# A row-wise scale-and-add kernel: VectorE's program as one loop, and the store queued ahead of the second half of X

### What does this kernel compute?

```python
# r_initial, r_X: (16384, 2048) f32; alphas: (2048, 1); bias: (2048,)
scale = X @ alphas
return initial * scale + X + bias
```

### What was edited?

VectorE's loop over passes begins at pass 0, with no unrolled first pass, and there is a semaphore for each half and row where there was one count for all dot products and one for the shifts of each engine. The bias is copied in four pieces of 512 columns, each as soon as its bank is spread; VectorE and GpSimd wait for all four. On SyncE the store of tile n - 1 is issued ahead of X of tile n's second half; in the last two tiles it stays behind it.

```diff
-        dots_done = sem("dots_done")
-        shifts_done = sem("shifts_done")
-        pool_shifts_done = sem("pool_shifts_done")
+        dotted = [[sem(f"dotted{h}_{r}") for r in range(HALF_ROWS)] for h in range(HALVES)]
+        shifted = [[sem(f"shifted{h}_{r}") for r in range(HALF_ROWS)] for h in range(HALVES)]
         mixes_done = sem("mixes_done")
...
             wait_mixes(0, 0)
             load_x(1, 0)
             wait_mixes(0, 1)
+            store(0, 0)
             load_x(1, 1)
-            store(0, 0)
-            with sp.Fori(1, PASSES) as k:
+            def first_loads(n, k, s):
+                wait_mixes(k * SLOTS + (s - 1), 0)
+                load_x(n, 0)
+                sp.wait_ge(stored[s], k * DMA_DONE)
+                load_init(n, s)
+                wait_mixes(k * SLOTS + (s - 1), 1)
+            with sp.Fori(1, PASSES - 1) as k:
                 for s in range(SLOTS):
                     n = k * SLOTS + s
-                    wait_mixes(k * SLOTS + (s - 1), 0)
-                    load_x(n, 0)
-                    sp.wait_ge(stored[s], k * DMA_DONE)
-                    load_init(n, s)
-                    wait_mixes(k * SLOTS + (s - 1), 1)
+                    first_loads(n, k, s)
+                    store(k * SLOTS + (s - 1), (s - 1) % SLOTS)
                     load_x(n, 1)
-                    store(k * SLOTS + (s - 1), (s - 1) % SLOTS)
+            for n in range(TILES - SLOTS, TILES):
+                first_loads(n, n // SLOTS, n % SLOTS)
+                load_x(n, 1)
+                store(n - 1, (n - 1) % SLOTS)
             for first, after in LAST_PIECES:
...
             nc.vector.memset(ones[:], 1.0).then_inc(ones_ready, 1)
             dve.wait_ge(alphas_spread, BANKS)
-            dve.wait_ge(bias_ready, 1)
-            for s in range(SLOTS):
-                for h in range(HALVES):
-                    dots_and_shifts(s, h, first=s == 0 and h == 0)
-                    mixes(s, 0, s, h)
-            with dve.Fori(1, PASSES) as k:
+            dve.wait_ge(bias_ready, BANKS)
+            with dve.Fori(0, PASSES) as k:
                 for s in range(SLOTS):
+                    tiles = k * SLOTS + (s + 1)
+                    loads = k * (SLOTS * DMA_DONE) + (s + 1) * DMA_DONE
                     for h in range(HALVES):
-                        dots_and_shifts(k * SLOTS + s, h)
-                        mixes(k * SLOTS + s, k, s, h)
+                        dve.wait_ge(x_loaded[h], loads)
+                        for i, r in enumerate(ROW_ORDER):
+                            if i:
+                                dve.wait_ge(dotted[h][ROW_ORDER[i - 1]], tiles)
+                            nc.vector.tensor_tensor_reduce(
+                                out=products[:], in0=x_halves[:, h, r], in1=alphas_all[:], scale=1.0,
+                                scalar=0.0, op0=ALU.mult, op1=ALU.add,
+                                accum_out=scales[:, h, r:r + 1]).then_inc(dotted[h][r], 1)
+                        for r in range(DVE_SHIFTS):
+                            nc.vector.tensor_tensor(x_halves[:, h, r], x_halves[:, h, r], bias_all[:],
+                                                    ALU.add).then_inc(shifted[h][r], 1)
+                        dve.wait_ge(dotted[h][ROW_ORDER[-1]], tiles)
+                        dve.wait_ge(shifted[h][DVE_SHIFTS - 1], tiles)
+                        if h == 0:
+                            dve.wait_ge(init_loaded[s], k * DMA_DONE + DMA_DONE)
+                        for r in range(HALF_ROWS):
+                            if r == DVE_SHIFTS:
+                                dve.wait_ge(shifted[h][HALF_ROWS - 1], tiles)
+                            row = init_tiles[:, s, h * HALF_ROWS + r]
+                            nc.vector.scalar_tensor_tensor(
+                                out=row, in0=row, scalar=scales[:, h, r:r + 1], in1=x_halves[:, h, r],
+                                op0=ALU.mult, op1=ALU.add).then_inc(mixes_done, 1)
         @block.gpsimd
         def _(pool):
-            def shifts(n, h):
-                for i in range(POOL_SHIFTS):
-                    r = ROW_ORDER[i]
-                    pool.wait_ge(dots_done, n * ROWS + (h * HALF_ROWS + i + 1))
-                    nc.gpsimd.tensor_tensor(x_halves[:, h, r], x_halves[:, h, r], bias_all[:],
-                                            ALU.add).then_inc(pool_shifts_done, 1)
-            pool.wait_ge(bias_ready, 1)
+            pool.wait_ge(bias_ready, BANKS)
             with pool.Fori(0, TILES) as n:
+                tiles = n + 1
                 for h in range(HALVES):
-                    shifts(n, h)
+                    for r in ROW_ORDER[:POOL_SHIFTS]:
+                        pool.wait_ge(dotted[h][r], tiles)
+                        nc.gpsimd.tensor_tensor(x_halves[:, h, r], x_halves[:, h, r], bias_all[:],
+                                                ALU.add).then_inc(shifted[h][r], 1)
         @block.scalar
...
-            act.wait_ge(bias_spread, BANKS)
-            nc.scalar.copy(bias_all[:], products[:]).then_inc(bias_ready, 1)
+            for b in range(BANKS):
+                act.wait_ge(bias_spread, b + 1)
+                nc.scalar.copy(bias_all[:, b * BANK:(b + 1) * BANK],
+                               products[:, b * BANK:(b + 1) * BANK]).then_inc(bias_ready, 1)
```

More of the change, by code:

```diff
@@ L151, in _ @@
         def _(dve):
[L152 to L186, removed]
```

### Where does the old version spend its time?

The page is one execution under the profiler, slowest core; times in us unless marked ns, Lnnn a source line. Parts: engine busy times, 40 slices in busy tenths (PEclk is TensorE's granted clock), DMA queues, the critical chain, the costliest instruction groups (busy, mean ns, idle before and its releaser), DMA issues.

```text
span 937.7 us, 1180 instructions
## 1 busy us (share of the span) xinstructions
PE 14.0 (1%) x16; PEld 5.1 (1%) x16; DVE 792.9 (85%) x449; ACT 3.1 (0%) x2; POOL 287.2 (31%) x68
## 2 busy tenths in 40 slices
PE   5000000000000000000000000000000000000000
PEld 2000000000000000000000000000000000000000
DVE  1999999988897888979889698896988979889793
ACT  1000000000000000000000000000000000000000
POOL 0333333331233312333123332133321333213330
DMA  9999999999999999999999999999999999999998
GB/s 403 447 414 400 439 448 415 435 445 436 417 428 442 425 447 447 407 435 456 417 433 426 432 439 447 431 418 433 454 417 442 442 411 445 442 422 432 428 433 351
DMA packets 9539, 402.68 MB, mean 429 GB/s; under 512 B 1073, under 2 KB 1089, under 8 KB 1089
## 3 DMA queue, kind: packets, MB, share of 16 engines
q1 hardware_dynamic: 9504, 402.66, 99.6%
q10 hardware_dynamic: 34, 0.02, 0.0%
HBM read 268.45 MB, written 134.22 MB: 429 GB/s over the span
## 4 chain that ended last, share of the span: by engine, by line
DMA 45%; issue 23%; DVE 18%; DVEq 1%; SPq 0%
DMA x_halves<-in_r_X_dram 45%; DVE init_tiles L184 12%; DVE x_halves L162 4%; DVE scales L156 1%; DVE products L156 1%; DVEq L41 0%; DVEq L197 0%; SPq L94 0%; DVEq L167 0%; DVEq L177 0%; DVEq L155 0%
## 5 line engine op out<-in xcount | busy, mean ns | idle before, releaser
L210 POOL TENSOR_TENSOR x_halves<-x_halves,bias_all 128x2048 f32<-128x2048 f32 x64 | 286.9, 4504 | 622.5 <-DVE scales L156 622.5
L156 DVE CUSTOM_DVE_ANT_0 products<-x_halves,alphas_all 128x2048 f32<-128x2048 f32 x128 | 293.8, 2296 | 83.7 <-DMA x_halves<-in_r_X_dram 62.4
L184 DVE SCALAR_TENSOR_TENSOR init_tiles<-init_tiles,scales,x_halves 128x2048 f32<-128x2048 f32 x128 | 292.4, 2347 | 46.1 <-DMA init_tiles<-in_r_initial_dram 44.6
L162 DVE TENSOR_TENSOR x_halves<-x_halves,bias_all 128x2048 f32<-128x2048 f32 x64 | 204.0, 3225 | 0.0
L156 DVE DVE_READ_ACCUMULATOR2_ANT scales<- 128x1 f32 x128 | 17.9, 140 | 0.0
L143 PE MATMUL alphas_all<-init_tiles,ones 1*128 1x512 f32 x8 | 7.2, 1072 | 3.0 <-DMA init_tiles<-in_L_rec_alphas_dram 3.0
L147 PE MATMUL products<-init_tiles,ones 1*128 1x512 f32 x8 | 7.0, 1056 | 0.0
L147 PEld LDWEIGHTS products<-init_tiles,ones 1*128 1x128 f32 x8 | 2.7, 332 | 4.2 <-issue 4.2
L143 PEld LDWEIGHTS alphas_all<-init_tiles,ones 1*128 1x128 f32 x8 | 2.5, 325 | 6.1 <-issue 6.1
L227 ACT COPY bias_all<-products 128x2048 f32<-128x2048 f32 x1 | 1.9, 1866 | 13.8 <-PE products L147 13.8
L227 ACT ACT_TABLE_LOAD x1 | 1.3, 1283 | 1.9 <-issue 1.9
## 6 DMA issues: line engine op xcount, KB each, us to landing
x_halves<-in_r_X_dram SPq DMA_DIRECT2D x32, 4096.0 KB, 29.6
out_dram<-init_tiles SPq DMA_DIRECT2D x1, 4096.0 KB, 29.6
out_dram<-init_tiles SPq DMA_DIRECT2D x2, 2048.0 KB, 13.6
init_tiles<-in_r_initial_dram SPq DMA_DIRECT2D x16, 29.0
out_dram<-init_tiles SPq DMA_DIRECT2D x15, 51.8
init_tiles<-in_L_rec_alphas_dram ACTq DMA_DIRECT2D x1, 8.0 KB
init_tiles<-in_L_rec_bias_dram ACTq DMA_DIRECT2D x1, 8.0 KB, 6.9
```

The costliest lines, as they stand in the source:

```text
L156: nc.vector.tensor_tensor_reduce(out=products[:], in0=x_halves[:, h, r], in1=alphas_all[:], scale=1.0, scalar=0.0, op0=ALU.mult, op1=ALU.a ...
L162: nc.vector.tensor_tensor(x_halves[:, h, r], x_halves[:, h, r], bias_all[:], ALU.add).then_inc(shifts_done, 1)
L184: nc.vector.scalar_tensor_tensor(out=row, in0=row, scalar=scales[:, h, r:r + 1], in1=x_halves[:, h, r], op0=ALU.mult, op1=ALU.add).then_in ...
L210: nc.gpsimd.tensor_tensor(x_halves[:, h, r], x_halves[:, h, r], bias_all[:], ALU.add).then_inc(pool_shifts_done, 1)
```

### What were the times without the change?

| what | before |
|---|---|
| time, median of 3 runs (lowest to highest) | 938.63 us (938.25 to 940.08) |
| the profiled execution: its time, and its span | 939.47 us, 937.7 us |
| DVE (VectorE) busy | 792.9 us, 85% |
| POOL (GpSimd) busy | 287.2 us, 31% |
| DMA: bytes, mean rate | 402.68 MB, 429 GB/s |
| ACT (ScalarE) copy of the bias: start, duration | 17.02 us, 1.87 us |
| first dot product starts | 19.03 us |
| DVE waits for X, in all | 62.4 us |
| DVE waits for initial, in all | 44.6 us |

### Faster or slower?

Slower: a run takes 0.51% more time than it did.

| | before | after |
|---|---|---|
| time, median (lowest to highest) | 938.84 us (938.25 to 940.08), 6 runs | 944.08 us (941.81 to 944.20), 6 runs |
| ratio to before, 95% interval | | 1.0051 (1.0040 to 1.0061) |
| span of the profiled execution | 937.7 us | 942.3 us |

The change makes the kernel 0.5% slower, 5.2 us by the medians, and the two profiled spans differ by 4.6 us.

A forecast was written before the change was run, and what follows sets the result against it. The transfer queue was taken to bound the kernel. Twelve tiles +2 us, last store piece +0.5 and earlier bias copy -1.2 summed to +1.3 us, giving 939.8 us, range 935.8 to 944.0.

The forecast's parts named there:

- The queue bounds the kernel, and time moves only where it runs empty: Transfer queue: packets fill 99.6% of the sixteen engines' span; bytes unchanged, so only empty stretches can change the time.
- VectorE's one loop and the finer semaphores are neutral: VectorE's program: one loop and finer semaphores were said to leave its durations alone.
- The store comes some 3.9 us ahead of the queue's end: Steady tiles: store issued 25.1 us after a landing with 29.0 us of transfers queued behind it, so 3.9 us lead.
- Each steady tile loses 0.17 us, 2 us in twelve: Twelve tiles in the new order: lead 0.2 us short, some 0.17 us lost in each, about +2 us.
- The period is a closed cycle: 25.1 us on VectorE + 4.1 us of lead + 29.1 us of transfers: Steady tile of the new order: these parts were summed to a period of 58.33 us, against 58.16 before.
- A lead of 4.1 us is wanted, as one of 2.3 us lost 1.8 us at the start: Start: X and store issued 2.3 us ahead of a landing took 30.9 us instead of 29.1, so 4.1 us wanted.
- The last store piece comes late and costs 0.5 us: End: VectorE reaches the last tile some 5 us later; last store piece has about 3.5 us lead, +0.5 us.
- The start gains 1.2 us, by the earlier bias copy: Start: four-piece bias copy ends about 1.2 us earlier, and the early hole shrinks from 1.8 to 0.6 us.
- Half a microsecond more of wanted lead costs 6 us in twelve tiles and gives 944 us: Slower case for the twelve tiles: wanted lead half a microsecond more, 6 us lost, 944 us; slower had chance 0.32.

### Why the prediction saw the mechanism and gave it too little

The main cause of the slowdown is the store's new place. With it alone the old kernel took 943.99 us, and with all the rest of the change but the old place 938.40 us, beside 938.78 us before. The store is then issued on a short backlog: the median from its issue to its landing fell from 51.8 to 23.7 us, of which the transfer itself is 19.3. With the same order and a release 2.2 us earlier (one bias addition of VectorE left out in each second half) the time was back at 939.81 us, so it is the short backlog and not the order that costs. Tile by tile the loss goes with the time that the first of the sixteen engines still had to work when the store was issued: 0.79 us on the mean where that was under 1 us, 0.05 us where it was 2 to 3 us (72 stores of six kernels; it shows within the changed kernel alone too, where VectorE does the same work in every tile). The measured time was 944.08 us, where 939.8 had been said: slower by 5.2 us and not by 1.3. The time lies at the upper bound of the range (944.0, passed by 0.08 us), and the chance that came true, slower by over 0.2%, had been given as 0.32, behind no change with 0.47.

- *The queue bounds the kernel, and time moves only where it runs empty.* Right in substance: VectorE's busy time did not change, and the loss lies in the transfers. But the queue's busy share rose from 99.6% to 99.7% while it lost; waiting was inside stretched packets, not in empty stretches.
- *VectorE's one loop and the finer semaphores are neutral.* Right: without the store's new place the rest of the change measured 0.9993 of before, interval 0.9983 to 1.0003, with the four-piece bias copy in it.
- *The store comes some 3.9 us ahead of the queue's end.* Right: the median store landed 23.7 us after its issue, and less its own 19.3 us these are 4.4 us.
- *Each steady tile loses 0.17 us, 2 us in twelve.* This is the step that failed by most. Measured were 4.3 us over twelve tiles (58.64 against 58.27 us a tile, 12 x 0.37 = 4.4). The mechanism, a lead too short, was right; the term was mis-sized. The lead was taken against the landing, which is that of the last of sixteen engines, while the first was done with initial 1.6 to 3.3 us sooner: in the twelve tiles it had 0.2 to 2.3 us left when the store was issued.
- *The period is a closed cycle: 25.1 us on VectorE + 4.1 us of lead + 29.1 us of transfers.* Wrong as a model: 1.2 us more on VectorE in each tile (a memset waited for) brought 1 us in all (945.08 us), not twelve times 1.2.
- *A lead of 4.1 us is wanted, as one of 2.3 us lost 1.8 us at the start.* This price does not carry over. It was that of an X issued late; with the store alone put ahead of X, a store issued 2.6 us ahead of the same landing lost about 0.1 us. The loss was also read as a hole ahead of X, while the packet records put 1.5 of the 1.8 us in X's last two packets, where the store follows it; the new order too lost more where X follows the store (4.6 us on the average of the sixteen engines) than where the store follows initial (1.9 us).
- *The last store piece comes late and costs 0.5 us.* Wrong place: the two last pieces landed 4.84 to 4.87 us after the one before in both kernels. But the last two tiles and the end lost 1.4 us, where the old order returns: X and store of tile 14 were issued into the same short backlog, and that X alone lost 2.3 us on the average of the sixteen engines, 1.7 us at its landing.
- *The start gains 1.2 us, by the earlier bias copy.* Measured 1.1 us, but mostly for another reason: with the bias copied in one piece and the store put first it was 1.7 us. The first dot product did begin 1.3 us earlier (17.73 against 19.03 us); with the old order kept, the median was only 0.4 us below that of the kernel before, within its interval.
- *Half a microsecond more of wanted lead costs 6 us in twelve tiles and gives 944 us.* By its own sum it would be 8 us (25.1 + 4.6 + 29.13 = 58.83 us a tile against 58.16) and 945.9 us. That the measured 944.08 us stands beside this number is luck, as the measured sum has other terms. Likewise 938.63 + 1.3 would be 939.9 us, not 939.8.

Sum of the readings: -1.1 + 4.3 + 1.4 = +4.6 us, the difference of the two spans.

What stays open: why a transfer issued on a short backlog is paid for at its end, where the next one follows, rather than at its beginning. Issuing the next one 10 us later left 943.14 us, so it is not mainly that the two are issued together. Open too is why the last engine, whose landing VectorE sees, lost 5.8 us at the landing of initial in the changed kernel, and 0.4 us there with 1.2 us more of VectorE's work in each tile.

### What carries over to other kernels?

On a queue that is busy all the time, ask of each transfer how long the backlog is when it is issued. Reordering two issues leaves the bytes alone but can take that backlog from some 32 us to 4 us, and here this cost about 0.37 us a tile. Read it from issue to landing less the transfer's own time, and leave some microseconds beyond what a landing suggests (here 6.6 us were nearly enough), because the landing is that of the last engine and the first is done sooner: a store lost little here when the first engine had 2 us or more left. Do not carry the price of one late transfer over to another kind. A queue's busy share near 100% does not show such losses; the period of a steady tile does.

### What did the runs show of the hardware that was not expected?

- The engines of one queue drift apart under a long backlog (0.6 us between first and last landing of a transfer at the start, 3.8 us at the end of the kernel before), and a short backlog goes with engines that stay closer together (2.2 us at the end of the changed kernel; 0.7 to 1.6 us in tiles 2 to 13 with 1.2 us more of VectorE's work ahead of each store).
- Time lost at a passage between transfers shows as longer packets (up to 3.8 us where the median 64 KB packet takes 2.418 us), and it counts as busy.
- On the average of the sixteen engines most of the loss is paid in the last packets of the transfer that was issued late, some 18 us after the issue of a store, and not at its beginning (4.6 against 1.9 us in the changed kernel).
- The loss that comes with a store goes with the work that the first of the sixteen engines has left at its issue: 0.79 us where under 1 us is left, 0.51 at 1.0 to 1.5, 0.23 at 1.5 to 2.0, 0.05 at 2 to 3 us. An X of 32 KB packets issued with 2.4 us left on the first engine still lost 1.2 us.
